# Tails of two sequences as one run of 100 columns, and narrow matmuls term by term in turn

## The chip, the core and the metric

The kernel runs on one core of a Trainium2 chip. The core has a matrix engine (TensorE, PE in the profile; the loading of its weights is shown as PEld), VectorE (DVE), ScalarE (ACT), GpSimd (POOL) and SyncE (SP, which only issues DMAs here). PE reads SBUF and writes PSUM; DVE and ACT read both and write SBUF; POOL works in SBUF. Each engine has its own stream of instructions, in an order that the kernel writes down, and they meet through semaphores. The metric is the device time of the program in microseconds. Before the change it was 619.62 us, the median of three runs (618.3 to 620.17).

## The reference

Three layers are computed in float32 over 32 sequences (images with their texts) of 36 image tokens and 128 text tokens, 164 in all, of width 256:

```python
h = patchify(x) @ W.T + b                     # 36 tokens of 768 values each -> 256
h = concat([h, txt], axis=1)                  # (32, 164, 256)
h = h + attn(layernorm(h))                    # causal, one head of 256, Q K V without bias
h = h + ffn(layernorm(h))                     # an attention of 16 heads with tokens in two classes
```

The first attention is `softmax(mask(Q K^T / 16)) V`. The last layer has 16 heads of 16; the classes come from the similarity of each query to a global vector, scaled over all tokens by their minimum and maximum, so nothing of the second attention can start before the first phase is through for every sequence. At the end stands a projection with bias.

## The kernel before

The work is cut into 16 pairs of sequences. A sequence has T = 164 tokens; 128 of them (P) fill the partitions, 36 (TAIL) are left over. The tails of the two sequences of a pair share a tile: rows 0 to 35 are the first one's, rows 64 to 99 the second one's, with GAP = 64 between the starts, so PT = 100 rows. Products keep float32 accuracy by splitting each operand into a high and a low float16 part (a leading index of 2 in `x1t`, `qt`, `wvs`, `wv2`), and by three products, high x high, high x low and low x high, over two chunks of the contraction (KC = 2): six matmuls for each result, which `HALVES` and `split_product` (line 480) write.

**First phase.** For each pair n the steps are, by the names of their functions: `stats1` and `norm1` (DVE: layer norm, with `rstd` on POOL for the root, result `rs`), `t1` (PE: transposes to pT), `x1t_high` (ACT) and `x1t_low` (DVE: high and low part into `x1t`), `qproj` (PE, into pP; W_Q and W_K are multiplied into one beforehand, and the scores take `qt` and `x1t`), `qt_copy` (ACT), `qt_low` (DVE), `scores` (PE, into pS), `masks` (DVE), `exps_first` and `exps_tails` (ACT), `vproj` (PE, values into pV), `v_copy` (ACT), `ptrans` and `context` (PE), `h1_stats2` (DVE), `rstd` again (POOL), `norm2` (DVE), `t2` (PE), `x2t_high`, `x2t_low`, then the queries and keys of the second attention: `qcols` (PE, into pP), `q_high` (ACT), `q_low` (DVE), `kcols` (PE, into pP again, so it waits for `q_low`), `k_high`, `k_low`, with `simparts` in between. The next `qproj` writes pP too. In line 738 one helper writes all the low parts; the tile tells which: khl is `k_low`, qt is `qt_low`, qhl is `q_low`.

`run_steps` (line 63) sets the order. It is given a list of stages with a lag each; step s emits, for each stage in the order of the list, its work for pair s - lag. Steps 6 to 15 are a hardware loop that is unrolled twice (two steps a turn), the others are written out. PE's order in a step (line 616) is: embed, `ptrans`, `qproj`, `context`, `qcols`, `t1`, `scores`, `simparts`, `kcols`, `vproj`, `t2`. The embedding of patches (line 443) fills steps up to 5. DVE's order is in line 887, ACT's in 726, POOL's in 437: there `rstd` of norm 1, `rstd` of norm 2, `register_copies` (each q's first five tokens again behind its last).

`vproj` (line 515) makes the values of one pair: 12 matmuls with 128 columns of `x1t` as weights (one set of six for each sequence), then six with 64 columns for the tail of the first sequence and six with 36 for the second, all against 256 columns of `wvs`. The 64 columns of the first tail reach 28 into the second sequence; the rows they make are used by nothing. `scores` has the same shape: 12 of 128 columns, six of 64, six of 36 for the tails, against 128 and 164 columns.

**Values of the second attention.** These are not in the steps of the loop. `value_part` and `value_terms` (lines 163 to 176) make them for one pair in three parts: part 0 and 1 the first 128 tokens of each sequence, part 2 the tails. The first pair's go into idle stretches at the end of the first phase, the second pair's (`second_values`, line 590) there too, eight pairs lie between the phases (line 1143) and six in the first two steps of the second phase, between the first logits (line 1262). `v_evac` on ACT takes them out of PSUM.

Of the kernel before, what the change touches and what calls it, by code (L numbers as in the profile page):

```python
# [7 lines left out]
F16 = mybir.dt.float16  # L8
# [5 lines left out]
B, D = 32, 256  # L14
NTOK, NTXT = 36, 128
T = NTOK + NTXT
PATCH = 768
H, DH, REG = 16, 16, 5
P = 128
# [32 lines left out]
def need(eng, sem, count):  # L52

    if not isinstance(count, int) or count > 0:
        eng.wait_ge(sem, count)
# [7 lines left out]
def run_steps(eng, stages, first, loop_from, loop_to, last, unroll):  # L63

    def one(step, t, u):
        for lag, total, emit in stages:
            if t is not None and (lag + total <= loop_from or lag >= loop_to):  # L70
                continue
            if t is None:
                n = step - lag
                if 0 <= n < total:
                    emit(n, n % unroll, n // unroll)
            else:
                emit(t * unroll + (u - lag), (u - lag) % unroll, t + (u - lag) // unroll)

    for step in range(first, loop_from):
        one(step, None, 0)  # L80
    with eng.Fori(loop_from // unroll, loop_to // unroll) as t:
        for u in range(unroll):
            one(None, t, u)
    for step in range(loop_to, last):
        one(step, None, 0)
# [74 lines left out]
        nc.scalar.activation(vall[0:PT, p, 2, :], tails[0:PT, 0:D], ACT.Copy, scale=1 / UP).then_inc(done, 1)  # L160


def value_terms(pe, dst, x, b, t, w, wv2):

    terms = [(i, j, c) for c in range(KC) for i, j in HALVES]
    for m, (i, j, c) in enumerate(terms):
        mm = pe.matmul(dst, x[:, i, c, b * T + t:b * T + t + w], wv2[:, j, c, :], start=(m == 0), stop=(m == len(terms) - 1), skip_group_check=True)  # L167
    return mm


def value_part(pe, x, wv2, part, first, tails):

    if part < 2:
        return value_terms(pe, first[:, part * D:(part + 1) * D], x, part, 0, P, wv2)
    value_terms(pe, tails[0:GAP, 0:D], x, 0, P, GAP, wv2)
    return value_terms(pe, tails[GAP:PT, 0:D], x, 1, P, TAIL, wv2)


def first_phase(nc, block, sem, keep, scratch, xt, txt, w_tok, b_tok, a_wqt, a_wkt, a_wv, f_wqkv, f_wqt, f_g, f_wp, f_bp, consts, consts16):

    con, ident16, ident, h0, ht, wv2, wp, bp, vall, parts_of_sim, spread, regs, cls, ones2, blank, early, halves = keep
    with ExitStack() as ctx:
        def sb(name, shape, dt=F32):
            return ctx.enter_context(nc.sbuf_tensor(name, shape, dt))
# [32 lines left out]
        rs1, rs2 = sb("rs1", [P, 3]), sb("rs2", [P, 3])  # L217
        x1, x2 = sb("x1", [P, 3, D]), sb("x2", [P, 3, D])
        x1t = [sb(f"x1t{j}", [P, 2, KC, 2 * T], F16) for j in range(2)]
        x2t = [sb(f"x2t{j}", [P, 2, KC, 2 * T], F16) for j in range(2)]  # L220
        qt = sb("qt", [P, 2, KC, 2 * T], F16)
        v0 = [sb(f"v0_{j}", [P, 2, D]) for j in range(2)]
# [11 lines left out]
        def ps(name, shape):  # L234
# [10 lines left out]
        ld_xi = [sem(f"ld_xi{j}") for j in range(3)]  # L245
        ld_h = [sem(f"ld_h{j}") for j in range(2)]
        names = ("cleared e_done e_evac wqk_done wqk_hi wqk_lo wv_hi wv_lo w2_hi w2_lo wg_hi gsq_ready gss_done gss_ready grn_ready gn_ready gblk_ready "
                 "wg_done wg_ready id16_ready st1_done mv1_done ve1_done rs1_done x1_ready t1_done x1t_hi x1t_lo qt_done qt_hi qt_lo "
                 "v_done v_ready s_done sm_done nm_ready p_ready sum_added rsum_ready pt_done pts_ready pv_done h1_done "
                 "st2_done mv2_done ve2_done rs2_done x2_ready t2_done x2t_hi x2t_lo q_done q_hi q_lo q_dup k_done k_hi k_lo "  # L250
                 "sim_done sim_evac inverted dve_turn pool_turn act_turn").split()
# [9 lines left out]
        st_reg, ld_wp = sem("st_reg"), sem("ld_wp")  # L261

        EARLY = 3
        CLEARED = 24
        LASTV = NPAIR + 3
        NS = 20
        LOOP = (6, 16)
# [117 lines left out]
        @block.gpsimd  # L385
        def _(pool):
            spreads = [(spread[32 * r:32 * r + 32, 30 + 32 * (r % 2) + r // 2:31 + 32 * (r % 2) + r // 2], 1.0) for r in range(4)]
            for i, (t, value) in enumerate(((ht[32:64, :, :], 0.0), (p2[:, P:P + PT], 0.0), (mx[96:P, :], 0.0),
                                            (mv1[96:P, :, :], 0.0), (mv2[96:P, :, :], 0.0), (su[:, :], 1.0),
                                            (mhalf[:, :], -0.5), (wg[:, :, :, :], 0.0),  # L390
                                            (regs[:, 0, :], 0.0), (regs[:, 1, :], 1.0), (regs[:, 2, :], 0.0), (regs[0:32, 0, 0:REG], -MASKED),
                                            (regs[0:32, 1, 0:REG], 0.0), (regs[0:32, 2, 0:REG], 1.0), (cls[:, :, :], 0.0), (ones2[:, :], 1.0),
                                            (obp[:, H:32], 1.0), (obp[:, 32 + H:64], 1.0), (spread[:, :], 0.0), *spreads, (blank[:, :], 0.0))):
                pool.memset(t, value).then_inc(s["cleared"], 1)
                pool.wait_ge(s["cleared"], i + 1)
            def weights(n, k, half):

                pool.wait_ge(s["gss_ready"], 1)
                pool.tensor_tensor(grn[:, :], gss[:, :], mhalf[:, 0:KC], ALU.pow).then_inc(s["grn_ready"], 1)
                pool.wait_ge(s["grn_ready"], 1)  # L400

            def rstd(mv, ve, rs, i):
                def emit(n, k, half):
                    pool.wait_ge(s[f"mv{i}_done"], (n + 1) * 3)
                    pool.sem_inc(s["pool_turn"], 1)
                    pool.tensor_scalar(ve[:, :], mv[:, :, 1], EPS, 1.0, ALU.add, ALU.mult).then_inc(s[f"ve{i}_done"], 1)  # L406
                    pool.wait_ge(s[f"ve{i}_done"], n + 1)
                    pool.tensor_tensor(rs[:, :], ve[:, :], mhalf[:, :], ALU.pow).then_inc(s[f"rs{i}_done"], 1)  # L408
                    pool.wait_ge(s[f"rs{i}_done"], n + 1)
                return emit  # L410

            def register_copies(n, k, half):

                pool.wait_ge(s["q_lo"], n + 1)
                pool.sem_inc(s["pool_turn"], 1)
                for i in range(2):
                    t3 = qhl[k][:, i, :, :, :].rearrange("p c b t -> p (c b) t")
                    pool.tensor_copy(t3[:, :, T:TQ], t3[:, :, 0:REG]).then_inc(s["q_dup"], 1)
                    pool.wait_ge(s["q_dup"], 2 * n + i + 1)
                    pool.sem_inc(s["pool_turn"], 1)  # L420

            def blank_stacks(first):

                def emit(n, k, half):
                    pool.wait_ge(s["e_evac"], NE)
                    pool.wait_ge(s["wqk_done"], 1)
                    pool.wait_ge(s["wv_lo"], 1)
                    for j in range(3):
                        pool.wait_ge(st_he[j], 16 * ((NE + 2 - j) // 3))
                    for j in range(first, first + 2):  # L430
                        k32 = stack(early, j)[1].bitcast(F32)
                        for c in range(KC):
                            pool.memset(k32[64 * c + 32:64 * c + 64, :], TWO_ONES).then_inc(blank_set, 1)
                            pool.wait_ge(blank_set, 2 * j + c + 1)
                return emit

            run_steps(pool, [(1, 1, weights), (1, NPAIR, rstd(mv1, ve1, rs1, 1)), (3, NPAIR, rstd(mv2, ve2, rs2, 2)), (4, NPAIR, register_copies),
                             (LASTV - 3, 1, blank_stacks(0)), (LASTV - 2, 1, blank_stacks(2))],
                      0, 6, 16, NS, 2)

        @block.tensor
        def _(pe):
# [72 lines left out]
            def vproj(n, k, half):  # L515

                if isinstance(n, int) and n == 0:
                    pe.wait_ge(s["wv_lo"], 1)
                need(pe, s["h1_done"], n * 3)
                for b in range(2):  # L520
                    split_product(pV[:, 0, b * D:(b + 1) * D], lambda i, c: x1t[k][:, i, c, b * T:b * T + P], lambda i, c: wvs[:, i, c, :])
                for b in range(2):
                    w = GAP if b == 0 else TAIL
                    mm = split_product(pV[GAP * b:GAP * b + w, 1, 0:D], lambda i, c: x1t[k][:, i, c, b * T + P:b * T + P + w],
                                       lambda i, c: wvs[:, i, c, :])
                mm.then_inc(s["v_done"], 1)

            def scores(n, k, half):
                pe.wait_ge(s["qt_lo"], n + 1)
                need(pe, s["sm_done"], 3 * n)  # L530
                for b in range(2):
                    split_product(pS[:, b * P:(b + 1) * P], lambda i, c: qt[:, i, c, b * T:b * T + P],
                                  lambda i, c: x1t[k][:, i, c, b * T:b * T + P])
                for b in range(2):
                    w = GAP if b == 0 else TAIL
                    mm = split_product(pS[GAP * b:GAP * b + w, 2 * P:2 * P + T], lambda i, c: qt[:, i, c, b * T + P:b * T + P + w],
                                       lambda i, c: x1t[k][:, i, c, b * T:b * T + T])
                mm.then_inc(s["s_done"], 1)

            def ptrans(n, k, half):  # L540
# [960 lines left out]
```

## Time and profile before

| what | value |
|---|---|
| median of three runs | 619.62 us |
| the profiled execution | 620.52 us, of which the span is 618.7 us |
| mean granted clock of PE | 0.965 |
| PE busy | 563.4 us, 91% |
| DVE, ACT, POOL busy | 68%, 54%, 23% |
| first phase, values between, second phase | to about 288 us, to about 328 us, to the end |
| one step of the loop in the first phase | 13.5 us |

A busy PE is a modelled figure: a matmul's end is set later than the moment from which the next can start, so the starts of blocks tell more than the lengths of single matmuls. In the chain of waits each piece stands for the time in which this work, and not another, held up the end. In the timeline a bracket at the end of a row tells how long the engine had been idle before it and who ended that.

### The profile page before, as it was taken

What the parts mean: (1) busy time and instruction counts of PE and PEld (TensorE: products, weight loads), DVE (VectorE), ACT (ScalarE), POOL (GpSimd) and SP (SyncE); (2) the same over time, 40 slices, a digit from 0 to 9 for tenths busy, and PEclk for the clock granted to TensorE, in tenths of its full rate; (3) what the DMA queues carried; (4) which work ended last, traced back from release to release, by engine and by line L of the source; (5) the groups of instructions that cost most, each with busy time, mean ns of one, the idle gap of its engine ahead of it and who ended that gap; (6) DMA issues with size and microseconds to landing.
All of it is one profiled execution on the core that took longest, in us unless ns stands there. A gap on an engine that the chain in (4) does not pass through costs nothing.

```text
span 618.7 us, 24466 instructions
## 1 busy us (share of the span) xinstructions
PE 563.4 (91%) x8641; PEld 385.4 (62%) x8641; DVE 417.7 (68%) x1084; ACT 331.9 (54%) x859; POOL 139.5 (23%) x348
## 2 busy tenths in 40 slices
PE   4767899999999999978997999999999999999995
PEld 3655677777776777656774655555555555555552
DVE  0246778888888888873155677777777777777731
ACT  0015355656565565553325566666667666666671
POOL 4010111221121122310202133223322233322320
PEclk9978999999999999998997699999999999999997
DMA  7741155444554533469211132233322233322100
GB/s 229 210 141 48 54 94 87 96 89 105 103 98 96 117 73 72 108 143 122 42 15 27 49 89 83 81 92 91 84 68 78 80 91 87 83 84 77 57 25 23
DMA packets 67370, 53.94 MB, mean 87 GB/s; under 512 B 44568, under 2 KB 56728, under 8 KB 67320
## 3 DMA queue, kind: packets, MB, share of 16 engines
q1 hardware_dynamic: 67320, 53.27, 36.8%
q8 instruction: 32, 0.52, 0.4%
q14 instruction: 18, 0.15, 0.1%
HBM read 30.19 MB, written 18.19 MB: 78 GB/s over the span
## 4 chain that ended last, share of the span: by engine, by line
PE 75%; DVE 9%; ACT 5%; issue 5%; POOL 2%; DMA 2%; SPq 1%; DVEq 0%; POOLq 0%; ACTq 0%
PE pO L1227 13%; PE pP L484 11%; PE pB L1175 9%; PE pX L1280 9%; PE pX L1244 3%; PE pP L454 3%; PE pV L484 3%; PE pS L484 3%; PE pB L167 3%; PE pO L167 3%; PE pT L491 3%; ACT of L1330 2%; PE pX L1258 2%; PE pA L1175 2%; DVE x L800 2%
## 5 line engine op out<-in xcount | busy, mean ns | idle before, releaser
L1396 DVE TENSOR_REDUCE mx<-pA 128x3 f32<-128x492 f32 x256 | 159.4, 664 | 77.9 <-PE pA L1175 77.7
L1336 ACT ACTIVATE em<-pB 128x507 f32<-128x507 f32 x256 | 142.0, 592 | 34.7 <-PE pB L1175 34.4
L1175 PE MATMUL pB<-early 51*64 51x169 f16 (+1 forms) x1536 | 92.3, 243 | 5.7 <-DVE mx L1396 2.2
L1175 PE MATMUL pA<-early 50*64 50x164 f16 (+1 forms) x1536 | 90.2, 241 | 0.0
L1227 PE MATMUL pO<-em,vm 128*32 128x169 f32 (+1 forms) x2048 | 81.6, 322 | 0.0
L1175 PEld LDWEIGHTS pB<-early 51*64 51x64 f16 (+1 forms) x1536 | 55.8, 104 | 38.9 <-issue 30.2
L1280 PE MATMUL pX<-wp,of 128*128 128x256 f32 (+2 forms) x256 | 56.4, 413 | 12.7 <-POOL of L1044 12.7
L484 PE MATMUL pP<-x2t,wqk 128*128 128x328 f16 x384 | 59.9, 306 | 4.2 <-DVE x2t L848 2.7
L1227 PEld LDWEIGHTS pO<-em,vm 128*32 128x32 f32 (+1 forms) x2048 | 40.9, 109 | 31.5 <-issue 24.8
L1175 PEld LDWEIGHTS pA<-early 50*64 50x64 f16 (+1 forms) x1536 | 52.5, 105 | 1.7 <-issue 1.7
L484 PEld LDWEIGHTS pP<-x2t,wqk 128*128 128x128 f16 x384 | 35.7, 98 | 25.4 <-issue 5.5
L406 POOL TENSOR_SCALAR ve<-mv 128x3 f32<-128x3 f32 x32 | 6.3, 196 | 187.0 <-DVE mv L795 186.8
L1280 PEld LDWEIGHTS pX<-wp,of 128*128 128x128 f32 (+2 forms) x256 | 30.9, 163 | 26.7 <-POOL of L1044 19.5
L1324 ACT ACTIVATE os<-pO 128x256 f32<-128x256 f32 x64 | 24.8, 387 | 30.1 <-PE pO L1227 30.1
L484 PE MATMUL pV<-wvs,x1t 128*128 128x256 f16 (+2 forms) x384 | 39.7, 274 | 0.0
L692 ACT ACTIVATE qsq<-pP 128x656 f32<-128x656 f32 x16 | 11.5, 717 | 50.3 <-PE pP L484 50.3
L454 PE MATMUL pP<-wt,early 128*128 128x256 f32 x108 | 30.7, 449 | 8.4 <-DMA early<-xt 5.0
L1044 POOL TENSOR_TENSOR of<-of 128x10 f32<-128x10 f32 x32 | 6.7, 209 | 134.4 <-ACT of L1330 134.4
L484 PEld LDWEIGHTS pV<-wvs,x1t 128*128 128x128 f16 (+2 forms) x384 | 31.0, 101 | 7.0 <-issue 3.4
L1330 ACT ACTIVATE of<-pX 128x361 f32<-128x361 f32 x32 | 15.1, 473 | 35.4 <-PE pX L1259 35.4
L800 DVE TENSOR_SCALAR x<-h,mv,rs 128x256 f32 (+1 forms) x64 | 23.9, 416 | 12.9 <-POOL rs L408 12.9
L491 PE MATMUL pT<-con,x 128*128 128x128 f32 (+1 forms) x192 | 26.5, 274 | 6.6 <-DVE x L800 6.6
(174 smaller groups left out, 1004.5 us busy)
## 6 DMA issues: line engine op xcount, KB each, us to landing
q_stack<-qhl SPq DMA_DIRECT2D x64, 84.5 KB, 3.5
k_stack<-khl SPq DMA_DIRECT2D x64, 82.0 KB, 5.1
early<-k_stack SPq DMA_DIRECT2D x64, 82.0 KB
early<-q_stack SPq DMA_DIRECT2D x56, 89.8 KB
vall<-x2t SPq DMA_DIRECT2D x15, 328.0 KB, 4.8
out<-ot SPq DMA_DIRECT2D x16, 256.0 KB
early<-xt SPq DMA_DIRECT2D x9, 384.0 KB, 3.7
h<-txt SPq DMA_DIRECT2D x16, 184.0 KB
```

The lines of the kernel that those rows point to most:

```text
L167: mm = pe.matmul(dst, x[:, i, c, b * T + t:b * T + t + w], wv2[:, j, c, :], start=(m == 0), stop=(m == len(terms) - 1), skip_group_check=True)
L454: mm = pe.matmul(pP[:, n % 2, 0:D], xi[n % 3][:, c, :], wt[:, c, :], start=(c == 0), stop=(c == KE - 1))
L484: mm = pe.matmul(dst, lhs(i, c), rhs(j, c), start=(m == 0), stop=(m == len(terms) - 1), skip_group_check=True)
L491: mm = pe.transpose(pT[:, c, j * P:j * P + w], x[0:w, j, c * P:(c + 1) * P], ident[0:w, 0:w])
L800: dve.tensor_scalar(x[0:w, j, :], rows(n, j), mv[0:w, j, 0:1], rs[0:w, j:j + 1], ALU.subtract, ALU.mult).then_inc(s[ready], 1)
L1175: mm = pe.matmul(bank[c][GAP * m:GAP * m + w, u * rw:(u + 1) * rw], left[k][at:at + rows, slot * lw + c0:slot * lw + c0 + w], right[k][at: ...
L1227: return pe.matmul(pO[32 * q:32 * q + 32, u, G * TQ:(G + 1) * TQ], vm[k][rows, tail * VP + 17 * h:tail * VP + 17 * h + 32], em[rows, 2 * g ...
L1280: mm = pe.matmul(dst, of[b][:, first + c * step:first + c * step + w], wp[:, c, :], start=(c == 0), stop=(c == KC - 1))
L1324: nc.scalar.activation(os_[:, 2 * G:2 * G + 2, :], pO[:, :, G * TQ:G * TQ + P], ACT.Copy)
L1330: nc.scalar.activation(of[k % 2][:, 0:OFT + TT], pX[:, 0, 0:OFT + TT], ACT.Copy).then_inc(s["of_copied"], 1)
L1336: nc.scalar.activation(em[:, i, :], pB[i % 2][:, 0:3 * TQ], ACT.Exp).then_inc(s["e_ready"], 1)
L1396: dve.tensor_reduce(mx[k % 2][:, 3 * first:3 * first + 3], pA[first % 2][:, 0:3 * T].rearrange("p (u t) -> p u t", t=T), AX_X, ALU.max).th ...
```

## The change

Three edits.

1. `vproj`: POOL lays the two tails of `x1t` side by side in a new tile `x1tt` (2 x 2 x 100 columns; columns 36 to 63 are set to zero once, at the start), in two copies for each pair, and PE makes both tails in six matmuls of 100 columns. `tail_columns` stands in POOL's list between the two `rstd`, with lag 2 like `vproj`. It waits until `x1t` of its pair is there and until `vproj` of the pair before has read `x1tt`.
2. `scores`: the 64-column and the 36-column matmul of each term follow each other; before, all six of one came ahead of all six of the other.
3. `value_part`: the same turn by turn for the tails of later values.

```diff
-def value_terms(pe, dst, x, b, t, w, wv2):
+def value_part(pe, x, wv2, part, first, tails):
+
+    runs = ((first[:, part * D:(part + 1) * D], part * T, P),) if part < 2 else ((tails[0:GAP, 0:D], P, GAP), (tails[GAP:PT, 0:D], T + P, TAIL))
     terms = [(i, j, c) for c in range(KC) for i, j in HALVES]
     for m, (i, j, c) in enumerate(terms):
-        mm = pe.matmul(dst, x[:, i, c, b * T + t:b * T + t + w], wv2[:, j, c, :], start=(m == 0), stop=(m == len(terms) - 1), skip_group_check=True)
+        for dst, t, w in runs:
+            mm = pe.matmul(dst, x[:, i, c, t:t + w], wv2[:, j, c, :], start=(m == 0), stop=(m == len(terms) - 1), skip_group_check=True)
     return mm
...
+        x1tt = sb("x1tt", [P, 2, KC, PT], F16)
...
+                                            (x1tt[:, :, :, TAIL:GAP], 0.0),
...
+            def tail_columns(n, k, half):
+                pool.wait_ge(s["x1t_lo"], 2 * n + 2)
+                need(pool, s["v_done"], n)
+                pool.sem_inc(s["pool_turn"], 1)
+                src = x1t[k][:, :, :, :].rearrange("p i c (b t) -> p (i c) b t", b=2)[:, :, :, P:T]
+                dst = x1tt[:, :, :, :].rearrange("p i c t -> p (i c) t")
+                for b in range(2):
+                    pool.tensor_copy(dst[:, :, GAP * b:GAP * b + TAIL], src[:, :, b, :]).then_inc(s["x1tt_ready"], 1)
...
-            run_steps(pool, [(1, 1, weights), (1, NPAIR, rstd(mv1, ve1, rs1, 1)), (3, NPAIR, rstd(mv2, ve2, rs2, 2)), (4, NPAIR, register_copies),
+            run_steps(pool, [(1, 1, weights), (1, NPAIR, rstd(mv1, ve1, rs1, 1)), (2, NPAIR, tail_columns), (3, NPAIR, rstd(mv2, ve2, rs2, 2)), (4, NPAIR, register_copies),
...
                     split_product(pV[:, 0, b * D:(b + 1) * D], lambda i, c: x1t[k][:, i, c, b * T:b * T + P], lambda i, c: wvs[:, i, c, :])
-                for b in range(2):
-                    w = GAP if b == 0 else TAIL
-                    mm = split_product(pV[GAP * b:GAP * b + w, 1, 0:D], lambda i, c: x1t[k][:, i, c, b * T + P:b * T + P + w],
-                                       lambda i, c: wvs[:, i, c, :])
-                mm.then_inc(s["v_done"], 1)
+                pe.wait_ge(s["x1tt_ready"], 2 * n + 2)
...
+                split_product(pV[0:PT, 1, 0:D], lambda i, c: x1tt[:, i, c, :], lambda i, c: wvs[:, i, c, :]).then_inc(s["v_done"], 1)
...
-                for b in range(2):
-                    w = GAP if b == 0 else TAIL
-                    mm = split_product(pS[GAP * b:GAP * b + w, 2 * P:2 * P + T], lambda i, c: qt[:, i, c, b * T + P:b * T + P + w],
-                                       lambda i, c: x1t[k][:, i, c, b * T:b * T + T])
+
+                terms = [(i, j, c) for c in range(KC) for i, j in HALVES]
+                for m, (i, j, c) in enumerate(terms):
+                    for b in range(2):
+                        w = GAP if b == 0 else TAIL
+                        mm = pe.matmul(pS[GAP * b:GAP * b + w, 2 * P:2 * P + T], qt[:, i, c, b * T + P:b * T + P + w], x1t[k][:, j, c, b * T:b * T + T],
+                                       start=(m == 0), stop=(m == len(terms) - 1), skip_group_check=True)
```

PE's stream at the end of a step of the first phase, before the change (pS are the scores, pV the values, pP the keys' columns, pT the transposes of `t2`; the sizes are columns of weights x columns streamed):

```order
L484 MATMUL pS<-x1t,qt 128x128 x12
L484 MATMUL pS<-x1t,qt 64x164 x6
L484 MATMUL pS<-x1t,qt 36x164 x6
L607 MATMUL pR<-x2t,wg 32x82 x24
L612 MATMUL pR<-qsq,obp 32x82 x8
L484 MATMUL pP<-x2t,wqk 128x328 x12
L484 MATMUL pV<-wvs,x1t 128x256 x12
L484 MATMUL pV<-wvs,x1t 64x256 x6
L484 MATMUL pV<-wvs,x1t 36x256 x6
L491 MATMUL pT<-con,x 128x128 x2
```

The same place after the change, from the last of the six turns of the scores' tails on:

```order
L544 MATMUL pS<-x1t,qt 64x164
L544 MATMUL pS<-x1t,qt 36x164
L615 MATMUL pR<-x2t,wg 32x82 x24
L620 MATMUL pR<-qsq,obp 32x82 x8
L490 MATMUL pP<-x2t,wqk 128x328 x12
L490 MATMUL pV<-wvs,x1t 128x256 x12
L490 MATMUL pV<-wvs,x1tt 100x256 x6
L497 MATMUL pT<-con,x 128x128 x2
```

Six matmuls a pair are gone, those of 64 and 36 columns of pV are one run of 100, and the scores' tails alternate.

POOL's stream in the first step of a turn of the loop, before (ve and rs are the two operations of `rstd`, qhl those of `register_copies`):

```order
L406 TENSOR_SCALAR ve<-mv 128x3 [waits first_mv1_done]
L408 TENSOR_TENSOR rs<-ve,mhalf 128x3 [waits first_ve1_done]
L404 ISA [waits first_rs1_done]
L406 TENSOR_SCALAR ve<-mv 128x3 [waits first_mv2_done]
L408 TENSOR_TENSOR rs<-ve,mhalf 128x3 [waits first_ve2_done]
L414 REGISTER_ALU [waits first_rs2_done]
L418 COPY qhl<-qhl 128x4x5 [waits first_q_lo]
```

And after:

```order
L403 TENSOR_SCALAR ve<-mv 128x3 [waits first_mv1_done]
L405 TENSOR_TENSOR rs<-ve,mhalf 128x3 [waits first_ve1_done]
L410 ISA [waits first_rs1_done]
L416 COPY x1tt<-x1t 128x4x36 [waits first_x1t_lo,first_v_done]
L416 COPY x1tt<-x1t 128x4x36
L401 REGISTER_ALU
L403 TENSOR_SCALAR ve<-mv 128x3 [waits first_mv2_done]
L405 TENSOR_TENSOR rs<-ve,mhalf 128x3 [waits first_ve2_done]
```

The two copies stand right behind the `rs` that `norm1` on DVE waits for, and ahead of `rstd` of norm 2.

## Rows read from the trace of the kernel before

**Rows 1.** The page's first part: busy time, share, instructions of engines.

```profile
PE 563.4 (91%) x8641; PEld 385.4 (62%) x8641; DVE 417.7 (68%) x1084; ACT 331.9 (54%) x859; POOL 139.5 (23%) x348
```

**Rows 2.** Chain of waits, two `k_high` two steps apart: start, us, what.

```profile
179.85 0.73 ACT khl L698
...
206.91 0.73 ACT khl L698
```

**Rows 3.** Timeline of one turn: start, us, engine, line, operation, count [idle before].

```profile
183.38 0.85 POOL L408 TENSOR_TENSOR rs<-ve,mhalf 128x3 f32<-128x3 f32 x1
...
184.47 0.73 DVE L800 TENSOR_SCALAR x<-h,mv,rs 128x256 f32 x2 [0.90 <-POOL rs L408]
...
186.26 0.83 DVE L738 SCALAR_TENSOR_TENSOR qt<-pP,qt 128x656 f16<-128x656 f32 x1
...
187.24 1.83 PE L484 MATMUL pP<-x2t,wqk 128*128 128x328 f16 x12 [0.23 <-DVE qt L738]
...
190.62 0.84 DVE L738 SCALAR_TENSOR_TENSOR qhl<-pP,qhl 128x656 f16<-128x656 f32 x1 [0.47 <-ACT qhl L693]
...
191.61 1.84 PE L484 MATMUL pP<-x2t,wqk 128*128 128x328 f16 x12
...
193.29 2.48 PE L484 MATMUL pV<-wvs,x1t 128*128 128x256 f16 x24
...
195.70 0.83 PE L491 MATMUL pT<-con,x 128*128 128x128 f32 x6
...
199.68 0.83 DVE L738 SCALAR_TENSOR_TENSOR qt<-pP,qt 128x656 f16<-128x656 f32 x1
...
200.66 1.83 PE L484 MATMUL pP<-x2t,wqk 128*128 128x328 f16 x12
...
203.89 0.84 DVE L738 SCALAR_TENSOR_TENSOR qhl<-pP,qhl 128x656 f16<-128x656 f32 x1
...
205.03 1.84 PE L484 MATMUL pP<-x2t,wqk 128*128 128x328 f16 x12
```

**Rows 4.** Chain of waits, values outside the loop's steady state.

```profile
82.42 2.32 PE pV L484 x24
...
261.51 2.32 PE pV L484 x24
...
281.02 2.93 PE pV L167 x24
```

**Rows 5.** Chain of waits, one pair of values between the phases.

```profile
295.70 2.43 PE pB L167 x24
```

**Rows 6.** Timeline at the end of the later values.

```profile
325.90 0.42 PE L1175 MATMUL pA<-early 50*64 50x164 f16 x12
...
329.18 0.26 PE L1175 MATMUL pB<-early 51*64 51x169 f16 x2 [1.08 <-issue]
```

**Rows 7.** PE by form, 194.60 to 194.95: shape, count | busy us, mean ns.

```profile
L484 PE MATMUL pV<-wvs,x1t 128*64 128x256 f16 x3 | 0.5, 281 | 0.0
...
L484 PE MATMUL pV<-wvs,x1t 128*36 128x256 f16 x1 | 0.3, 285 | 0.0
```

**Rows 8.** POOL by form, copies of two sizes.

```profile
L1016 POOL COPY vm<-vall 36x128 f32 x48 | 14.0, 292 | 11.8 <-POOL vm L1016 5.9 <-POOL vm L1010 5.9
...
L418 POOL COPY qhl<-qhl 128x20 f16<-128x20 f16 x32 | 7.9, 246 | 16.4 <-DVE qhl L738 10.5 <-POOL qhl L418 3.0 <-POOL rs L408 2.9
```

**Rows 9.** Timeline, POOL and DVE side by side at `norm2`, twice.

```profile
246.62 2.83 POOL L433 MEMSET early<- 32x656 f32 x4 [0.40 <-POOL qhl L418]
...
248.06 0.81 DVE L800 TENSOR_SCALAR x<-ht,mv,rs 100x256 f32<-100x256 f32 x1
...
260.40 0.73 DVE L800 TENSOR_SCALAR x<-h,mv,rs 128x256 f32<-128x256 f32 x2
...
260.60 0.28 POOL L418 COPY qhl<-qhl 128x20 f16<-128x20 f16 x1 [0.16 <-POOL qhl L418]
...
261.05 0.41 DVE L800 TENSOR_SCALAR x<-ht,mv,rs 100x256 f32<-100x256 f32 x1
```

More of the change, by code:

```diff
@@ L160, in values_out @@
         nc.scalar.activation(vall[0:PT, p, 2, :], tails[0:PT, 0:D], ACT.Copy, scale=1 / UP).then_inc(done, 1)
-def value_terms(pe, dst, x, b, t, w, wv2):
+def value_part(pe, x, wv2, part, first, tails):
+    runs = ((first[:, part * D:(part + 1) * D], part * T, P),) if part < 2 else ((tails[0:GAP, 0:D], P, GAP), (tails[GAP:PT, 0:D], T + P, TAIL))
     terms = [(i, j, c) for c in range(KC) for i, j in HALVES]
     for m, (i, j, c) in enumerate(terms):
-        mm = pe.matmul(dst, x[:, i, c, b * T + t:b * T + t + w], wv2[:, j, c, :], start=(m == 0), stop=(m == len(terms) - 1), skip_group_check=True)
-    return mm
[L171 to L176, printed above, removed]
+        for dst, t, w in runs:
+            mm = pe.matmul(dst, x[:, i, c, t:t + w], wv2[:, j, c, :], start=(m == 0), stop=(m == len(terms) - 1), skip_group_check=True)
+    return mm
 def first_phase(nc, block, sem, keep, scratch, xt, txt, w_tok, b_tok, a_wqt, a_wkt, a_wv, f_wqkv, f_wqt, f_g, f_wp, f_bp, consts, consts16):
@@ L247, in first_phase @@
         names = ("cleared e_done e_evac wqk_done wqk_hi wqk_lo wv_hi wv_lo w2_hi w2_lo wg_hi gsq_ready gss_done gss_ready grn_ready gn_ready gblk_ready "
-                 "wg_done wg_ready id16_ready st1_done mv1_done ve1_done rs1_done x1_ready t1_done x1t_hi x1t_lo qt_done qt_hi qt_lo "
+                 "wg_done wg_ready id16_ready st1_done mv1_done ve1_done rs1_done x1_ready t1_done x1t_hi x1t_lo x1tt_ready qt_done qt_hi qt_lo "
                  "v_done v_ready s_done sm_done nm_ready p_ready sum_added rsum_ready pt_done pts_ready pv_done h1_done "
@@ L263, in first_phase @@
         EARLY = 3
-        CLEARED = 24
+        CLEARED = 25
         LASTV = NPAIR + 3
@@ L521, in vproj @@
                     split_product(pV[:, 0, b * D:(b + 1) * D], lambda i, c: x1t[k][:, i, c, b * T:b * T + P], lambda i, c: wvs[:, i, c, :])
-                for b in range(2):
-                    w = GAP if b == 0 else TAIL
-                    mm = split_product(pV[GAP * b:GAP * b + w, 1, 0:D], lambda i, c: x1t[k][:, i, c, b * T + P:b * T + P + w],
-                                       lambda i, c: wvs[:, i, c, :])
-                mm.then_inc(s["v_done"], 1)
+                pe.wait_ge(s["x1tt_ready"], 2 * n + 2)
+                if isinstance(n, int) and n == 0:
+                    pe.wait_ge(s["cleared"], CLEARED)
+                split_product(pV[0:PT, 1, 0:D], lambda i, c: x1tt[:, i, c, :], lambda i, c: wvs[:, i, c, :]).then_inc(s["v_done"], 1)
             def scores(n, k, half):
```

## The prediction

> **What bounds the kernel now.** I read four views in this order: the page, the chain of waits over the first 330 us, the timeline of one double turn of the first loop, and again the chain where the first phase hands over to the second.
>
> The page has PE busy in 91% of the span [rows 1]. Taken alone this says that each matmul removed is time won. The chain says it less clearly: in steady state it passes through PE for one step and through DVE, POOL and ACT for the next, and two steps take 206.91 - 179.85 = 27.06 us [rows 2]. A chain that changes sides like this means two cycles of almost the same length, so I close the second one. It runs: `kcols` on PE, `k_high` on ACT, `k_low` and `stats1` on DVE, `rs` on POOL, `norm1`, `x2t_low` and `qt_low` on DVE, `qcols` on PE, `q_high` on ACT, `q_low` on DVE, and again `kcols`. Neither `vproj` nor the scores are in it. The timeline shows how tight it is [rows 3]. In the first step of a turn `qt_low` ends at 186.26 + 0.83 = 187.09 and `qcols` starts 0.15 us later, after 0.23 us in which PE had nothing to do. In the second step `qt_low` ends at 200.51 and `qcols` again starts 0.15 us later. So 0.15 us is the bare hand-over. `q_low` ends at 191.46 and `kcols` starts 0.15 us later: bare again. Only in the second step is there air: `q_low` ends at 204.73 and `kcols` starts at 205.03, 0.30 us later. Per two steps, then, a shorter PE can win 0.15 us and no more, however much it is shortened.
>
> Elsewhere PE does bound. In the steps that still embed patches, the chain stays on PE for a whole step and goes through `vproj`; at the end of the phase it goes through the last `vproj` and through `second_values` [rows 4]. Between the phases it is PE from pair to pair, 14 pairs of later values, a full one 2.43 us [rows 5], until the last of the first logits at 325.90. The next logits start at 329.18 after 1.08 us in which PE had nothing to do, so what PE runs behind 325.90 is not what they wait for [rows 6].
>
> **The change part by part.**
>
> *Pitch of matmuls.* The 12 matmuls of `kcols`, 328 columns each, take 193.29 - 191.61 = 1.68 us [rows 3]: 0.140 us each, 0.109 us for 256 columns, 0.070 us for 164, all at the pitch of a stream without waits. The modelled 0.27 us of a single one is latency and is not used.
>
> *Tails of `vproj`.* The block of 24 takes 195.70 - 193.29 = 2.41 us [rows 3]; its 12 full matmuls are 12 x 0.109 = 1.31, so the twelve narrow ones cost 1.10 us. They now are six of 100 columns, 6 x 0.109 = 0.65: 0.45 us less for PE. This is less than half of 12 x 0.109, because the runs of 64 and 36 columns already overlap: in a window that ends at 194.95 the first 36-column matmul has started when three of the six 64-column ones have [rows 7]. Eight pitches, 0.87, and 0.23 for the way into and out of the narrow shape make up the 1.10. I take it that 100 columns run as 128 do and need no such way; if they need it, 0.22 is won and not 0.45.
>
> *Term by term.* Since the second run starts with the third matmul of the first, the order in turn removes a lead of two pitches: 2 x 0.109 = 0.22 us for each pair of values, 2 x 0.070 = 0.14 for the scores. The 0.23 at both ends of these blocks stays.
> The Trainium skill (TensorE: Matmul & The Clock Gate, Part 3: Packing small matmuls) says that matmuls start and end strictly in program order. By that rule the two runs would not overlap before, and the order in turn would win six pitches a pair, 0.65 us in place of 0.22, and the 13 pairs 5.6 us more in all. The trace here disagrees [rows 7], so the measurement decides.
>
> *Copies on POOL.* Two copies a step of 4 x 36 elements. The nearest rows are 0.25 us for 20 elements and 0.29 for 128 [rows 8]: some 0.30 each, 0.6 a step. In POOL's queue they stand behind `rs` of norm 1, which ends at 184.23, so they run until about 185.2. The tails of `vproj` want them at 193.29 + 1.31 = 194.60, so there are 9 us of cover, and the new wait on PE ends at once; were it late, tails, `t2`, the transposes of P and `v_copy` would queue behind it. Behind the copies on POOL stands `rs` of norm 2, whose statistics are only taken after `qt_low` at 187.09. `v_done` of the pair before, which the copies wait for, comes with the end of that `vproj`, a step before 195.70 and so at 182.2, ahead of `rs`. The one memset more costs nothing: POOL does it at the start, long before the first tails.
>
> *What the copies do to DVE.* They start just when `norm1` starts (184.47), and `norm1` is in the cycle. Collisions can be read at one place: four memsets of POOL, 2.83 us in all, beside the three operations of `norm2`, of which the last took 0.81 in place of 0.41 [rows 9]: 0.40 us for an operation that meets a memset of 0.7 us. A second meeting goes the other way: the first two of `norm2` at 260.40 take 0.73, as `norm1` does at 184.47 [rows 3], and POOL's copy of 20 elements beside them is stretched to 0.28 from a mean of 0.25. Bounds: 0 to 0.40 per copy, 0 to 0.80 per step. The added operation is a copy, near to the second meeting in kind and in length (0.30 against 0.25, not 0.7). Its extra length over that row is about 0.05 us; I take that once, 0.05 us a step.
> The Trainium skill (SBUF — State Buffer, Who interferes with whom) says that VectorE's tensor_scalar in a two-port mode and a GpSimd operation exclude each other for a whole instruction. The memsets agree with it, the copy shows POOL as the one that waits; the rule speaks against this change and is the third rival below.
>
> *The sum, against the profiled execution (620.52 us; span 618.7).*
> Embedding steps: the chain holds three blocks of scores and one `vproj` there, 3 x 0.14 + 0.45 = 0.87.
> Loop, eleven steps from the last embedding step to the first one behind the loop: the 0.15 us of each second step, six times, 0.90, less 11 x 0.05 = 0.55 of collisions: 0.35. Here 11 x (0.45 + 0.14) = 6.5 us of PE work go, and nearly all become waiting for `qt_low` and `q_low`.
> End of the phase: `vproj` of the last pair 0.45 and `second_values` 0.22: 0.67.
> Between the phases: 14 pairs, of which the tails of the last run after the last logits and beside DVE: 13 x 0.22 = 2.86.
> Together 4.75 us: 615.8 for an execution like the profiled one. The median of the three runs, 619.62, lies 0.9 below the profiled one, so I forecast 619.62 - 4.75 = **614.9 us**.
>
> **The rivals.**
>
> *PE bounds the loop too.* For it: 91% busy, and a chain that is on PE for one whole step in two [rows 1, 2]. Against it: the hand-overs of 0.15 us at three of four places, in steps where PE also waits 0.23 [rows 3]. Then the loop gives 6.5 us in place of 0.35: 619.62 - 4.40 - 6.5 = 608.7.
>
> *The order in turn wins nothing* (two loads of weights in each round may take longer than the pitch, or the lead be inherent). Against it: once both runs are under way, they go on side by side [rows 7]. Left are two `vproj`, 0.90, and the loop's 0.35: 618.4.
>
> *The copies block `norm1`.* If each costs DVE what a memset did, 0.80 a step, the cycle grows by 11 x 0.80 = 8.8 us and gains its 0.90: 619.62 - 4.40 + 7.9 = 623.1, slower than before. The point from which it decides: above (4.40 + 0.90) / 11 = 0.48 us a step all gain is gone, above 0.65 it is measurably slower. For it: `norm2` beside the memsets [rows 9]. Against: copies are half as long, and the one seen beside `norm2` waited itself. Halfway, at 0.40 a step, it is 618.7.
>
> **How the numbers follow.** Forecast 0.70; PE-bound loop 0.06; no gain in turn 0.11; copies at about 0.4 a step 0.07; copies at over 0.65 a step 0.06. Within the forecast, collisions of 0 to 0.2 a step give 614.3 to 616.5, and a lead of two pitches and a half in place of two gives 0.7 more: 613.5 to 616.5. The range reaches to the no-gain side: 613.2 to 617.6; it leaves out the PE-bound loop, the slower case and most of the two near 618.5. A difference of 0.3%, about 1.9 us, is what can be told from no change: the forecast and the first rival are faster, 0.76, with a part of the two middle cases 0.79; 0.15 within it; 0.06 slower.
>
> **What would show it.** Right, if `vproj` takes about 1.96 us and has no 36-column matmuls; if PE then waits about 0.5 us a step ahead of `qcols` or `kcols`, with DVE named, and two steps of the loop still take 26.9 to 27.1; if a pair of values takes 2.2 in place of 2.43; if x1tt's copies run some 9 us ahead of their readers. The forecast is wrong if two steps take 25.9 (PE bounds), if the first two operations of `norm1` take well over 0.73 us (copies block them), if pairs still take 2.4, or if PE's wait for x1tt shows at all.

## The result and the profile after

The changed kernel takes 611.81 us (median of four runs, 609.88 to 612.44) against 619.62: a ratio of 0.987, with an interval of 0.984 to 0.990. A second comparison on another chip gave 610.82 against 619.17, 0.984 (0.981 to 0.987). The forecast was 614.9 with a range of 613.2 to 617.6: the sign was right, the time is below the range. The two profiled executions (620.52 and 609.88 us) are the slowest of before and the fastest of after, so their distance of 10.6 us is not the result.

Against [rows 1], the page after: PE's busy time fell by 19 us and its instructions by 96 (six a pair), POOL's rose by 10.5.

```profile
PE 544.3 (90%) x8545; PEld 376.3 (62%) x8545; DVE 416.4 (68%) x1084; ACT 331.7 (55%) x859; POOL 150.0 (25%) x381
```

Against [rows 3], the timeline of one turn of the loop after (start, us, engine, line, operation, count, idle before):

```profile
158.04 1.83 PE L490 MATMUL pP<-x2t,wqk 128*128 128x328 f16 x12 [0.81 <-DVE qt L746]
...
161.43 0.84 DVE L746 SCALAR_TENSOR_TENSOR qhl<-pP,qhl 128x656 f16<-128x656 f32 x1 [0.66 <-ACT qhl L701]
...
162.33 1.84 PE L490 MATMUL pP<-x2t,wqk 128*128 128x328 f16 x12
...
168.62 0.73 DVE L808 TENSOR_SCALAR x<-h,mv,rs 128x256 f32 x2 [1.11 <-POOL rs L405]
...
168.87 0.65 POOL L416 COPY x1tt<-x1t 128x144 f16<-128x144 f16 x2 [0.28 <-POOL rs L405]
...
171.38 1.83 PE L490 MATMUL pP<-x2t,wqk 128*128 128x328 f16 x12 [0.52 <-DVE qt L746]
...
178.59 0.82 PE L490 MATMUL pV<-wvs,x1tt 128*100 128x256 f16 x6
```

PE now waits 0.81 and 0.52 us ahead of `qcols`, with `qt_low` on DVE named, where it waited 0.23 and nothing. The copies end at 168.87 + 0.65 = 169.52 and are read at 178.59, 9.1 us later. The chain gives the loop's length, and the values against [rows 2, 4, 5] (start, us, what):

```profile
150.58 0.73 ACT khl L706
...
177.48 0.73 ACT khl L706
...
258.62 1.97 PE pV L490 x18
...
276.57 2.08 PE pV L169 x23
...
287.74 2.19 PE pO L169 x23
```

Two steps take 26.90 us, in place of 27.06 in one turn of the chain of before; `vproj` takes 1.97 in place of 2.32 in the chain (by the starts of its blocks 1.97 in place of 2.41), a pair of values 2.19 in place of 2.43. The 2.93 us of `second_values` in [rows 4] fell to 2.08, but not by the change alone: the granted clock in these 2.93 us was 0.81, in the 2.08 us it was 1.00. The end of the later values, against [rows 6]:

```profile
317.53 0.42 PE L1183 MATMUL pA<-early 50*64 50x164 f16 x12
...
320.80 0.26 PE L1183 MATMUL pB<-early 51*64 51x169 f16 x2 [1.32 <-issue]
```

Where the time came from is read best from the starts of PE's blocks, which no modelled end enters. The first logits are those into pA; the first paired logits are the first into pB, 3.3 us behind the last of the first ones, and from there on the two take turns. Stretches in us; before is the profiled execution and one more trace of that kernel, after the profiled one and three more:

| stretch | before | after | gain | forecast |
|---|---|---|---|---|
| embedding steps (first `qcols` to second `kcols`) | 20.62, 20.62 | 19.79 to 19.80 | 0.83 | 0.87 |
| loop (eleven steps, `kcols` to `kcols`) | 148.70, 148.70 | 147.70 to 147.75 | 0.97 | 0.35 |
| `vproj` of the last pair, in `qcols` to `qcols` | 12.31, 12.31 | 11.80 | 0.51 | 0.45 |
| last `qcols` to last `kcols`, where the clock was 1.0 | 4.71 | 4.48 | 0.24 | 0.22 |
| first value to the last of the first logits | 35.65, 35.66 | 32.58 | 3.07 | 2.86 |
| first paired logits to the end | 289.54, 289.98 | 287.27, 285.46, 288.26, 286.58 | 2.9 (means) | 0 |

The stretches that the forecast spoke of gained 5.6 us where it said 4.75. The last row is the miss: 2.9 us from there to the end, where no line was changed. Two stretches are left out because they differ between traces of the same code: up to the first `qcols` it takes 76.2 us in both traces of before and 74.7 to 75.9 after, but 75.2 in a later run whose code up to there is that of before; and the last `qcols` to the last `kcols`, with the stretches of half clock that fall into it, takes 6.39 and 4.71 us before, 4.48 to 7.37 after.

### The profile page after: what moved, and what is told of

The parts are those of the page before. It is cut to its first block, busy times and chain, and to the rows that moved or that the text cites. A ratio compares the mean times of both kernels' runs of the same rounds, so it can differ in the third digit from the quotient of the medians.

```text
span 608.1 us, 24349 instructions
## 1 busy us (share of the span) xinstructions
PE 544.3 (90%) x8545; PEld 376.3 (62%) x8545; DVE 416.4 (68%) x1084; ACT 331.7 (55%) x859; POOL 150.0 (25%) x381
## 4 chain that ended last, share of the span: by engine, by line
PE 64%; DVE 15%; issue 8%; ACT 6%; POOL 3%; DMA 2%; DVEq 1%; SPq 1%; POOLq 0%; ACTq 0%
PE pO L1235 13%; PE pB L1183 9%; PE pX L1288 9%; PE pP L490 8%; PE pX L1252 3%; PE pP L460 3%; DVE x L808 3%; PE pO L169 3%; PE pB L169 3%; ACT of L1338 3%; DVE st L799 2%; PE pX L1266 2%; POOL rs L405 2%; PE pA L1183 2%; DVE qt L746 2%
## 5 line engine op out<-in xcount | busy, mean ns | idle before, releaser
L490 PE MATMUL pP<-x2t,wqk 128*128 128x328 f16 x384 | 58.8, 303 | 10.5 <-DVE qt L746 7.2
L1288 PE MATMUL pX<-wp,of 128*128 128x256 f32 (+2 forms) x256 | 54.9, 408 | 13.0 <-POOL of L1052 13.0
L460 PEld LDWEIGHTS pP<-wt,early 128*128 128x128 f32 x108 | 23.7, 225 | 12.9 <-DMA early<-xt 5.1
L490 PE MATMUL pP<-x1t,wqks 128*128 128x328 f16 x192 | 29.3, 302 | 2.1 <-DVE khl L746 1.4
```

The costliest lines, as they stand in the source:

```text
L460: mm = pe.matmul(pP[:, n % 2, 0:D], xi[n % 3][:, c, :], wt[:, c, :], start=(c == 0), stop=(c == KE - 1))
L490: mm = pe.matmul(dst, lhs(i, c), rhs(j, c), start=(m == 0), stop=(m == len(terms) - 1), skip_group_check=True)
L1288: mm = pe.matmul(dst, of[b][:, first + c * step:first + c * step + w], wp[:, c, :], start=(c == 0), stop=(c == KC - 1))
```

## The experiments

The runs of before that stand beside each experiment give its ratio. Two theories were open at first: the change is worth what its own stretches show and the rest is a stretch of low clock that comes and goes (S), or the change itself keeps the clock up (C).

**The two kernels once more.** Nothing is edited.

> The kernel before, unchanged, for a second trace and for the granted clock of each execution. Theory S (the change is worth what its own stretches show, 5.3 us; the other 2.5 us of the 7.8 and the 5 more between the two profiles are stretches of low clock that fall by chance): the same time, ratio 0.998 to 1.002, and a second trace whose low-clock stretches lie elsewhere or are of another length than in the first (43 us of the span in the first, by a mean clock of 0.965). Theory C (the change itself keeps the clock up): every execution of before shows a mean clock near 0.965, and the stretches at half clock lie at the same places again, one of them at the second `qcols` from the end of the first phase.

> The changed kernel, unchanged, measured again against before on one chip. Theory S: 5.3 us faster, ratio 0.990 to 0.993, and mean clocks that overlap with those of before. Theory C: 7.8 us or more faster, ratio 0.987, and mean clocks that are higher than those of before throughout.

Measured: 620.2 us, ratio 1.000 (0.998 to 1.003), and 610.82, ratio 0.984 (0.981 to 0.987). The gain repeats and is larger than 5.6 us, so mere chance in one comparison is out. Neither theory held whole. The time is what C expected, not the 0.990 to 0.993 of S; and in the second trace of before the clock falls to one half behind the hand-over to the second phase again, for 17.1 us as in the first. But the mean clocks overlap, as S expected (0.972 to 0.977 for the changed kernel, 0.962 to 0.977 for the one before), and the low stretch that the first trace has near 279 us, at the end of the first phase, is not in the second.

**Edit 1 alone** (the 100 columns and POOL's copies, as in the diff of the change):

> Edit 1 alone: the values' tails as one run of 100 columns with POOL's copies; the scores and the later values in the old order. By the stretches of the first trace after: two `vproj` on the chain, 0.9 us, and the loop's 0.15 us in each second step, 0.9: 1.8 us faster, ratio 0.997; two steps of the loop take 26.9 us. If PE bounded the loop: 0.45 in each of 11 steps, 5 us or more. If the copies cost DVE 0.2 us a step or more, no gain: 619 to 620.

**Edit 3 alone** (later values in turn):

> Edit 3 alone: tails of later values term by term in turn. 13 pairs at 0.235 us between the phases and one ahead of them: 3.3 us faster, ratio 0.9947, a pair at 2.19 us, and two steps of the loop at 27.06 as before. If the forecast's rival held (no gain in turn): 2.43 a pair and ratio 1.0. Theory C would have it gain more than its own stretches show.

**Edit 2 alone** (scores' tails in turn):

> Edit 2 alone: the scores' tails term by term in turn, everything else as before. Theory P (of the loop's two cycles, the one that edit 2 shortens is PE's own stretch from qcols over the scores to kcols; the 0.45 us of vproj lies behind kcols and turns into waiting for qt_low): the eleven steps of the loop take 148.70 - 1.35 = 147.35 us, less than with edit 1 (149.13) and less than with all three (147.75), since no copies on POOL lengthen norm1; the embedding steps gain 0.3; together 1.7 us, 617.5. Rival Q (the loop wins only when both edits shorten PE): the loop keeps 148.2 to 148.7, and the time stays at 619. For the hand-over to the second phase: if edit 1 is what shortens the half-clock stretch there, this kernel keeps 17 us of half clock and 20.3 us for the first two steps behind the first paired logits; if it was chance, it may take 17.8 to 20.3.

Measured: 616.92 us, ratio 0.996 (0.993 to 0.998); 615.87, ratio 0.992 (0.989 to 0.995); 615.88 against 619.42, ratio 0.996 (0.993 to 0.999). By stretch, gains against before, with + for slower:

| stretch | edit 1 | edit 2 | edit 3 | all |
|---|---|---|---|---|
| embedding steps | -0.50 | -0.32 | 0.00 | -0.83 |
| loop | +0.42 | -1.38 | -0.01 | -0.97 |
| `vproj` of the last pair | -0.51 | 0.00 | 0.00 | -0.51 |
| values between the phases | 0.00 | 0.00 | -3.07 | -3.07 |
| first paired logits to the end | -2.8 | +0.5 | +0.2 | -2.9 |

Each column of an edit is one trace against the mean of before's two. Theory P held in the loop: edit 2 took it to 147.33 us where 147.35 was expected, and the effects in the loop add up; the expected time of 617.5 lies within the interval of what was measured. Edit 1 was expected to win 0.9 us in the loop, at 26.9 for two steps, and made it slower: two steps take 27.13. What it costs there shows in DVE's rows by shape, 110 to 245 us, for `norm1` and `norm2` together (count | busy us, mean ns of one | idle before), first of before's second trace, then of edit 2 alone, then of edit 1 alone:

```profile
L800 DVE TENSOR_SCALAR x<-h,mv,rs 128x256 f32 x38 | 13.9, 407 | 9.1 <-POOL rs L408 9.1
```

```profile
L803 DVE TENSOR_SCALAR x<-h,mv,rs 128x256 f32 x38 | 13.9, 407 | 9.1 <-POOL rs L408 9.1
```

```profile
L811 DVE TENSOR_SCALAR x<-h,mv,rs 128x256 f32 x38 | 14.2, 415 | 9.1 <-POOL rs L411 9.1
```

38 x 8 ns = 0.30 us over ten steps: 0.03 us a step, and only where POOL copies. The first operation of `norm1`, during which the first copy starts, carries it (413 ns on average before, 444 after, from the records of single operations). Eleven steps make 0.33 of the 0.42; where the rest lies is not shown. Edit 1's 0.45 us of PE work a step turned wholly into waiting; from the timeline of that kernel:

```profile
187.01 1.83 PE L496 MATMUL pP<-x2t,wqk 128*128 128x328 f16 x12 [0.81 <-DVE qt L749]
...
200.44 1.83 PE L496 MATMUL pP<-x2t,wqk 128*128 128x328 f16 x12 [0.52 <-DVE qt L749]
```

**The clock behind the hand-over.** The gain of the second phase lies mainly in the first two steps behind the first paired logits. Windows of these two steps, of before's second trace and then of two of after (window, us, PE, PEld, DVE, ACT, POOL busy, granted clock, DMA):

```profile
328.59:348.94 20.35, 18.03 (x302) 10.48 (x302) 10.64 (x20) 10.91 (x25) 4.60 (x10) 0.58 0.14 36
```

```profile
324.37:342.82 18.45, 15.87 (x302) 9.57 (x302) 10.76 (x20) 10.76 (x25) 4.07 (x9) 0.63 0.14 36
```

```profile
323.93:343.06 19.13, 16.46 (x302) 9.49 (x302) 10.84 (x20) 10.81 (x26) 4.06 (x9) 0.64 0.13 34
```

The same work takes 20.35, 18.45 and 19.13 us; the seven steps behind it, by the starts of ACT's exponentials, take 60.5, 59.8 and 59.8, at a clock of 1.0. A mean clock of 0.58 over 20.35 us is 2 x 0.42 x 20.35 = 17.1 us at 1.2 GHz, the lower level; 0.63 over 18.45 is 13.7. PE has waited 1.32 us just ahead, and in the step that follows it waits for DVE's `mx` again and again. So the clock was tested by itself: matmuls that nothing reads fill these waits.

```diff
                     has_b = not isinstance(n, int) or n >= 2
+                    if isinstance(n, int) and n == 2 and i % 2 == 0:
+                        for _ in range(8 if i == 0 else 5):
+                            pe.matmul(pX[:, 0, 0:D], wv2[:, 0, 0, 0:P], wv2[:, 0, 0, :], start=True, stop=True, skip_group_check=True)
```

> The kernel before, with 23 matmuls of 128x256 that nothing reads put into PE's waits of the third step of the second phase (8 ahead of the first pair of sets, 5 ahead of each of the other three), where the granted clock falls to one half in every trace so far, for 17 us in each of the three traces without edit 1. Theory S (the part of the gain that the edited stretches don't hold, some 2.5 us, is a shorter stretch of half clock behind the hand-over): with PE kept busy the clock stays at 1.0 there, the first two steps behind the first paired logits take about 16.0 in place of 20.3 us, and the time falls by 3 to 5 us to about 615. Rival R (the clock isn't what costs there: DMAs or the values' copies on POOL bind these steps): the clock stays up and the steps still take over 19 us; 619. If the filler itself delays the logits, both steps take longer and it is 620 or more.

> The changed kernel with the same 23 filler matmuls. Theory S: with the clock up in both, the difference between this kernel and the one before with the filler is the sum of the edited stretches alone, 5.4 us: 615 - 5.4 = 609.5, and it gains only 1 to 2.5 us over the changed kernel, less than the 3 to 5 of the kernel before. Rival C (the second phase of the changed kernel is faster for another reason than the clock): the difference stays 7.8 to 8.3 us, about 607, and both gain alike.

Measured: 614.67 us, ratio 0.991 (0.989 to 0.993), and 609.73, ratio 0.983 (0.980 to 0.986). The windows of the two steps, of before with the filler and of after with the filler:

```profile
327.66:342.91 15.25, 13.08 (x316) 8.08 (x314) 10.44 (x20) 10.59 (x25) 4.08 (x9) 1.00 0.17 43
```

```profile
326.13:341.68 15.55, 13.37 (x313) 8.22 (x316) 10.67 (x20) 10.58 (x26) 4.31 (x9) 1.00 0.17 42
```

The filler itself, between the first sets of that step, in the timeline of before with it:

```profile
327.34 0.72 PE L1186 MATMUL pX<-wv 128*128 128x256 f16 x5
328.55 0.26 PE L1175 MATMUL pB<-early 51*64 51x169 f16 x2 [0.49 <-DVE mx L1399]
```

The clock stays at 2.4 GHz, the two steps take 15.3 to 15.6 us, and from the first paired logits to the end it is 285.26 us in the one and 285.25 in the other. That the two agree so closely is luck: of its pieces, the two steps are 0.3 us longer in the second and the end of the kernel 0.3 shorter. The filler is worth 4.8 us to the kernel before and 1.1 to the changed one (609.73 against 610.82, on other chips), and with it the two differ by (0.9911 - 0.9828) x 619.4 = 5.1 us, near to the 5.6 of the edited stretches and, with some 2.4 either way by the two intervals, below the 7.8 to 8.3 of rival C. So theory S as it is worded in these two expectations held, that the extra gain is a shorter stretch of half clock; rivals R and C, that the second phase is faster for another reason than the clock, fell.

The Trainium skill (TensorE: Matmul & The Clock Gate, Part 1: The HAM clock gate) says that "the default state is throttled, and activity releases the throttle". These runs agree: the fill alone took the clock of the two steps from 0.58 to 1.00. The Trainium skill, in the same part, puts the penalty of the ramp at under 1% of a typical kernel's span. The one stretch at the lower clock that the filler removes here, in the middle of the kernel, cost 4.8 of 619 us, 0.8%: within that figure, and yet more than twice the 1.9 us that can be told from no change.

**Is the shorter stretch chance?** Two more traces of the changed kernel:

> The changed kernel once more, for the stretch of half clock behind the hand-over alone. If edit 1 shortens it, it is 10 to 14 us again, as in both traces so far, and the first two steps behind the first paired logits take 18.5 to 19.2 us; if which length comes is chance, 17 us and 20.3 us can come too.

> The same again: 10 to 14 us if edit 1 shortens the stretch of half clock, 10 to 17 us if it is chance.

Measured: 613.07 and 610.37 us in single runs; the two steps took 19.13 us (the third row of windows above) and 18.39. All four traces of the changed kernel show about 13.7 us at half clock there, both of the kernel before 17.1, edits 2 and 3 alone 17.1 each, edit 1 alone 17.80 x 2 x 0.29 = 10.3:

```profile
329.54:347.34 17.80, 15.10 (x302) 9.02 (x302) 10.54 (x20) 10.76 (x25) 4.07 (x9) 0.71 0.14 37
```

So in these traces, two of before and four of after, a kernel keeps its length from run to run, which speaks against mere chance; the single traces of the other kernels can't tell. That edit 1 as such brings it falls with the next kernel: it has all three edits and 17.1 us again. The kernel behind that one (the new order from the sixth step on) has all three edits too and 13.7 us, with 19.24 for the two steps.

**The order on DVE.** If after the change the loop is bound through DVE, and not by PE, then it is `norm1` (1.1 us) standing ahead of `x2t_low` and `qt_low` that holds up `qcols`.

```diff
-                            (3, NPAIR, sums), (1, NPAIR, norm1), (4, NPAIR, x2t_low), (LASTV, 1, inverses(14, 1)), (2, NPAIR, qt_low),
+                            (3, NPAIR, sums), (4, NPAIR, x2t_low), (LASTV, 1, inverses(14, 1)), (2, NPAIR, qt_low), (1, NPAIR, norm1),
```

> All three edits, and DVE's list in the first phase in another order: x2t_low and qt_low (and inverses) ahead of norm1 instead of behind it. Theory D (after the change the loop is bound by the cycle through DVE: k_low, stats1, rstd, norm1, x2t_low, qt_low, qcols): qt_low no longer waits for the three operations of norm1 (1.1 us), PE's waits of 0.8 and 0.5 us ahead of qcols shrink to the bare hand-over, two steps take 25.8 to 26.1 in place of 26.89, and eleven steps win 4.5 to 6 us: about 606. Rival E (PE or another engine bounds the loop): two steps stay at 26.8 or more, 611.

Measured: 610.76 us, ratio 0.984 (0.981 to 0.986): no faster than the changed kernel. Yet the loop fell from 147.74 to 140.06 us, more than expected, and two steps to 25.46. It was lost elsewhere: the first `qproj` to the first `qcols` took 37.3 us in place of 34.0, since in the embedding steps `norm1` is what the pipeline waits for (the next kernel shows it; 10.2 us of that stretch ran at half clock here and 3.4 in the changed kernel, so a part of the 3.3 us may be the clock's), and the two steps behind the hand-over took 20.37 with 17.1 us at half clock:

```profile
320.91:341.28 20.37, 17.97 (x302) 10.47 (x302) 10.86 (x20) 10.92 (x26) 4.54 (x10) 0.58 0.14 35
```

**The new order from the sixth step on, and with the filler.**

```diff
-                            (3, NPAIR, sums), (1, NPAIR, norm1), (4, NPAIR, x2t_low), (LASTV, 1, inverses(14, 1)), (2, NPAIR, qt_low),
+                            (3, NPAIR, sums), (1, 5, norm1), (4, NPAIR, x2t_low), (LASTV, 1, inverses(14, 1)), (2, NPAIR, qt_low), (1, NPAIR, norm1_late),
```

(`norm1_late` leaves out the first five pairs.)

> All three edits, and norm1 behind x2t_low and qt_low in DVE's list from the sixth step on only; the first five pairs keep the old order. With the old order in the embedding steps these should take 34.0 us from the first qproj to the first qcols, as in the changed kernel, in place of 37.3 us in the version with the new order throughout; the loop should take 140.1 us in place of 147.75. Theory D: 611 - 7.5 = 603.5. If the step at which the order changes holds the pipeline up, part of the 3.3 us stays: 605 to 607.

> The version before with the 23 filler matmuls in the third step of the second phase as well. If the two gains lie in different stretches they add: loop 140.1 us, 285.25 us from the first paired logits to the end, and 603.5 - 1 to 4 = 599.5 to 602.5. If the filler gains nothing here (clock already up behind the hand-over), it equals the version without.

Measured: 605.6 us, ratio 0.978 (0.974 to 0.982), and with the filler 602.7, ratio 0.972 (0.968 to 0.976), the fastest of all. The embedding steps are back at 34.0, the loop is 140.03 in both, and with the filler it is 285.08 us from the first paired logits to the end. The first of the two was expected at 603.5 and came 2 us higher: beside the two single runs of the changed kernel on the same chip (611.7 on average) it won 6.1 us, not 7.5. In its trace the part from the first paired logits to the end takes 287.79, 0.9 over the mean of the changed kernel; where the rest went is not shown. The second came 0.2 us above its 599.5 to 602.5. PE in the loop of the version without filler:

```profile
155.72 1.84 PE L490 MATMUL pP<-x2t,wqk 128*128 128x328 f16 x12
160.07 1.84 PE L490 MATMUL pP<-x2t,wqk 128*128 128x328 f16 x12
168.44 1.83 PE L490 MATMUL pP<-x2t,wqk 128*128 128x328 f16 x12
172.80 1.84 PE L490 MATMUL pP<-x2t,wqk 128*128 128x328 f16 x12
181.17 0.30 PE L490 MATMUL pP<-x2t,wqk 128*128 128x328 f16 x1
```

`qcols` no longer waits, one turn is 181.17 - 155.72 = 25.45 us, and `vproj` now stands in the chain of the loop:

```profile
160.07 1.84 PE pP L490 x12
161.91 1.97 PE pV L490 x18
```

So the PE work that the first two edits took out of the loop was there to be had, and DVE's order held most of it back: against the kernel before, the loop won 148.70 - 140.03 = 8.67 us. No run has the new order without the edits. Before the change PE was busy for 26.82 of the 27.05 us of a turn, so by an estimate from these rows the order alone could have won at most 0.23 us a turn there, 1.3 us in the loop.

## Why the prediction was wrong

The working held in most of its parts and broke at its border. The step that failed is the sum itself: its four terms end with the first logits of the second phase, and everything behind them stood in it with nothing, without a reason; the range made no allowance for it either. From the first paired logits to the end it gave 2.9 us on average. Without them the edited stretches make 619.62 - 5.6 = 614.0, inside the range.

Of the 2.9 us, 1.6 lie in the two steps behind the hand-over (20.3 us before, 18.8 on average after). Another 0.2 lies just ahead of them, from the first paired logits to their exponential: 1.13 to 1.14 us in every trace without edit 3, 0.91 in every one with it. Some 0.6 is the end of the kernel, from the exponentials of the last step on, and is not shown to come from the change: it takes 21.1 and 20.3 us before and 19.1 to 20.9 after, with another length of half clock in it each time (11.0 and 8.2 us before; 6.1, 2.8, 10.5 and 7.4 after). The rest is in small pieces between.

That the clock makes the difference in the two steps is shown by the filler, with which they take 15.3 and 15.6 us; why this kernel keeps 13.7 us at half clock and the one before 17.1 is not settled. The traces speak against pure chance, and edit 1 as such is excluded; what is left, and only argued, is the moment and the state in which PE comes to the hand-over, which every edit ahead of it shifts. No run varied that alone. The page of before had the low slices in its row of granted clocks, behind the hand-over in the 22nd and 23rd of 40, and the prediction did not weigh them:

```profile
PEclk9978999999999999998997699999999999999997
```

The terms, one by one:

- *Pitch, `vproj`, `second_values`, pairs.* 0.45 forecast for a `vproj`; the block went from 2.41 to 1.97 us, 0.44, and the two stretches that hold it on the path gained 0.50 and 0.51. 0.22 forecast for a pair, 3.07 / 13 = 0.236 measured. A hundred columns run as 128 do.
- *The loop's 0.15 us a turn.* This term was mis-sized: 0.35 us for the loop, 0.97 measured. "Neither `vproj` nor the scores are in it" was right for `vproj` and wrong for the scores. Edit 2 alone won 1.38 / 5.5 = 0.25 us a turn, more than the 0.15 that a shorter PE was to win at most. The chain of before was on PE from 187.24 to 206.91, for 19.67 of the 27.06 us and not for one step in two, and it ran over pS in both steps:

```profile
189.68 1.38 PE pS L484 x24
...
203.10 1.38 PE pS L484 x24
```

I had overruled it by bare hand-overs at which PE and DVE come ready together: at 191.61 and 200.66 of [rows 3] no idle time stands ahead of PE's block. Edit 1 won nothing in the loop.

- *Collisions.* 0.05 us a step forecast, about 0.03 to 0.04 measured. The value near to the copy's row was the right end to take; 0.40 was far off.
- *Copies on POOL.* 0.65 us for two, 9.1 us of cover, no wait for x1tt on PE: as said.

Of the rivals, the PE-bound loop (608.7) came nearest to the time, as far below it as the forecast was above, and had the wrong reason: two steps take 26.9, not 25.9. The order in turn wins, and the copies do not block `norm1`.

## What to carry to other kernels

A change to one phase is not priced until the next phase's start is: where PE waits at a hand-over, read the granted clock of the steps behind it in the trace of before, and allow for its loss in the range or fill the waits. Where two cycles are nearly equal, shortening the one only shows what the other costs; the order of the engine in the other cycle, on top of the edits, was worth 7.7 us in the loop here, more than the edited stretches together. And an order that is right in the steady state may be wrong in the steps that fill the pipeline: look at both by stretch, not at the total.

## What was not expected of the hardware

The half clock behind the hand-over has a length that a kernel kept between the traces taken of it (17.1, 17.1; about 13.7 four times), though its start differs, and 23 matmuls of 128x256, by an estimate 2.5 us of PE work at 0.109 us each, remove it and save the kernel before 4.8 us. Copies of 4 x 36 elements on POOL (352 ns each on average in the loop) cost the first operation of `norm1`, which the first of them meets, 31 ns on average, not their own length.
